# Sixteen probability buffers in place of twelve for the eight-wide attentions of a decoder

## The chip, the cores and the metric

The kernel runs on the eight cores of one Trainium2 chip. Each of four sequences belongs to a pair of cores. The number that counts is the device time of the slowest core, in microseconds (us). Three runs of the kernel before gave 1100.94, 1115.4 and 1150.11 us, a median of 1115.4 us. One further execution was profiled and took 1106.5 us; every row below is from it. On a core the engines are TensorE (PE; PEld is its weight load), VectorE (DVE), ScalarE (ACT), GpSimd (POOL) and SyncE (SP).

## The reference, cut to what matters

Four decoder layers run on x of 4 x 512 x 128, each with a self attention, a cross attention to 77 context rows and a feed-forward part, each behind a layer norm and added to x. The attentions come in two widths. Six of them have 16 heads of width 8 (eight-wide); three have heads of width 64. The change concerns the eight-wide ones alone:

```
L0_attn    512 keys, causal, ALiBi      x = x + softmax(q k' / sqrt(8) + bias) v Wo
L0_xattn   77 context keys, relu**2 in place of exp
L1_attn    512 keys, all of them
L2_attn    first 512 keys, causal, grouped keys (called L2_attn_g), then a window of 32 keys (L2_attn_l)
L3_xattn   77 context keys
```

For every head and every tile of 128 keys, the kernel computes p = exp(scale * (k q' - guard)), where the guard is the row maximum, and then adds v' p into the output of that head. A row of ones beside v gives the sum by which the output is divided. The array p (128 keys x up to 512 queries, float32) is the probability buffer of which this document speaks.

## The kernel before, in words

The program is a list of thirteen sublayers (L0_attn, L0_xattn, L0_ffn, L1_attn and so on), one after the other on all engines. In an eight-wide attention every engine walks through the same list of steps, which `plan_quads` writes out:

- **score** (L1480, with a mask at L1483): PE multiplies queries with keys into one of two PSUM banks; DVE takes the row maximum from it (L1623, into guard_thin). Score n waits until maximum n - 2 is taken.
- **guard**: PE turns the maxima of two heads (L1499), and ACT (L1694) and DVE (L1631) copy one row each into the operand q_heads.
- **expo** (L1531, with a mask at L1534; in causal stages an idle product, L550, stands ahead of it): PE multiplies keys with queries into one of two other PSUM banks, and ACT takes the exponential into a probability buffer (L1730). Expo n waits on PE until exponential n - 2 is done.
- **value** (L1568): for a quad of four heads and one tile of keys, PE multiplies four probability buffers with v, each in 32 columns of the array. 
- **lift** (L1706) copies a finished bank to SBUF, then PE rearranges it (L1583) and DVE divides.

The order comes in slots of four expos: two of the even pair of heads of a quad and two of the odd pair, which for 512 keys (four tiles) runs two slots behind the even pair. So the four buffers of a quad and tile are written over three slots, and the value step for them stands in the slot after, behind its second expo. There are 64 expos and 16 value steps in each of L0_attn, L1_attn and L2_attn_g. In L2_attn_l two tiles go together (32 expos, odd pair one slot behind), and L0_xattn and L3_xattn have 16 expos.

Buffer number n of the exponentials is `probs(n)`: four of them are the tensor p, the others lie in the large tensor v beyond the values themselves, from column MORE_P on. `probs_free` makes ACT (DVE in L0_xattn) wait until the value step that reads the buffer's last contents is done; `used` holds the number of that value step for each expo. In the rows below an exponential into p reads "p<-ps" and one into the tensor v "v<-ps".

Of the kernel before, what the change touches and what calls it, by code (L numbers as in the profile page):

```python
# [18 lines left out]
B, N, D = 4, 512, 128  # L19
# [372 lines left out]

THIN_V, CTX_V, MORE_P = 16 * 32, 8 * 1024, 4096
BIG_V, BIG_O = 5 * 16 * 128 + 128, 8 * N
LOCAL = 128 + STRIP
RING, KEYS = 6, N + 128
# [277 lines left out]
class Attention:  # L676
# [300 lines left out]
    def probs(self, n):  # L977

        co = self.sub.core
        if self.wide or n % 12 < 4:  # L980
            return co.p[:, n % (4 if self.wide else 12), :]
        at = MORE_P + (n % 12 - 4) * N
        return co.v[:, at:at + N]

    def probs_free(self, e, n):

        if self.wide and n >= 4:
            e.wait_ge(self.sub.s["valued"], n - 3)
        elif not self.wide and n >= 12:
            e.wait_ge(self.sub.s["valued"], self.used[self.order[n - 12]])  # L990

    def places(self, tiles):
        at, out = 0, []
# [1529 lines left out]
```

## Time and profile before

| | |
|---|---|
| three runs | 1100.94, 1115.4, 1150.11 us, median 1115.4 |
| the profiled execution | 1106.5 us |
| span of its slowest core (core 3) | 1104.7 us |
| span of its fastest core (core 1) | 1080.2 us |
| PE busy on core 3 | 945.3 us, 86% |
| DVE, ACT busy | 624.5 us (57%), 505.1 us (46%) |

A row of a timeline has the start in us, the duration in us, the engine, the line, the operation with output and input tile, the shapes, and a count when several follow each other. In square brackets stands how long the engine was idle before it and on what that ended. Durations of PE rows overlap, since products are pipelined. In a row of groups by line stand the busy time and the mean duration in ns, and behind the second bar the idle time before these instructions and what ended it. In a windows row the numbers are the length of the stretch, the busy time of each engine with its count of instructions, the mean TensorE clock that was granted (1.00 is 2.4 GHz, 0.50 is 1.2 GHz), the share of the DMA engines and GB/s.

### The profile page before, as it was taken

The page shows a single profiled execution, that of the slowest core. Times are in us where ns is not written, and L with a number is a line of the kernel's source. Part 1 is how long each engine was busy: PE and PEld are TensorE (multiplying, and loading weights), DVE is VectorE, ACT ScalarE, POOL GpSimd, SP SyncE. Part 2 cuts the span into 40 slices and gives each one's busy share as a digit, 9 for nine tenths or more (in the row PEclk, how much of TensorE's full clock was granted, in tenths as well). Part 3 has the DMA queues.
Part 4 walks back from the last instruction along what each step waited for, and adds up shares of the span by engine and source line. Part 5 has one row for each costly group of instructions (what it writes and reads, how often), then busy time and mean ns, then how long its engine had stood idle before and what let it go on. Part 6 is the DMA issues. An engine that isn't in the chain of part 4 may idle for free. (4 is left out here: it accounts for less than half of the span.)

```text
span 1104.7 us, 13654 instructions; the slowest of 8 cores (1080.2 to 1104.7 us)
## 1 busy us (share of the span) xinstructions
PE 945.3 (86%) x4829; PEld 572.7 (52%) x4829; DVE 624.5 (57%) x1390; ACT 505.1 (46%) x1018; POOL 39.9 (4%) x53
## 2 busy tenths in 40 slices
PE   2988888989878888999987878879879988889988
PEld 1554535644324344455653544458445654677657
DVE  2654374667442656776546752675657645685434
ACT  1344362344352476665522444235437524774432
POOL 3000000000000200000011000000200000001000
PEclk9898997977698999999999899989989998899689
DMA  4000100010000000000000000100000020001200
GB/s 126 1 1 1 68 13 29 11 67 1 0 1 12 11 1 0 1 1 1 1 31 30 1 1 1 52 1 2 8 1 1 1 79 32 1 1 41 122 1 6
DMA packets 3488, 20.88 MB, mean 19 GB/s; under 512 B 657, under 2 KB 1118, under 8 KB 2654
## 3 DMA queue, kind: packets, MB, share of 16 engines
q1 hardware_dynamic: 3422, 20.02, 5.3%
q8 instruction: 40, 0.66, 0.2%
q14 instruction: 26, 0.21, 0.1%
HBM read 19.88 MB, written 0.13 MB: 18 GB/s over the span
## 5 line engine op out<-in xcount | busy, mean ns | idle before, releaser
L550 PE MATMUL ps<-idle,identity_b 128*128 128x512 bf16 (+1 forms) x607 | 178.3, 378 | 34.9 <-ACT v L1730 12.6
L1730 ACT ACTIVATE p<-ps 128x512 f32<-128x512 f32 (+6 forms) x244 | 125.6, 526 | 161.0 <-PE ps L1528 94.3
L1623 DVE TENSOR_REDUCE guard_thin<-ps 128x1 f32<-128x512 f32 (+4 forms) x256 | 120.3, 495 | 97.9 <-PE ps L1483 66.0
L1552 PE MATMUL ps<-p,v 128*128 128x512 f32 (+5 forms) x368 | 149.5, 505 | 0.0
L1531 PE MATMUL ps<-q_heads,k_parts 128*128 128x512 f32 (+4 forms) x288 | 119.2, 436 | 14.5 <-ACT v L1730 8.1
L550 PEld LDWEIGHTS ps<-idle,identity_b 128*128 128x128 bf16 x607 | 60.6, 104 | 107.8 <-issue 36.9
L1526 PE MATMUL ps<-q_high,k_both 128*128 128x512 f32 (+4 forms) x184 | 109.4, 595 | 2.5 <-DVE q_low L1637 2.4
L1480 PE MATMUL ps<-k_parts,q_heads 128*128 128x512 f32 (+4 forms) x256 | 107.9, 442 | 3.8 <-DVE guard_thin L1623 3.3
L1730 ACT ACTIVATE v<-ps 128x512 f32<-128x512 f32 (+5 forms) x148 | 66.7, 473 | 89.2 <-PE ps L1568 61.2
L1623 DVE TENSOR_REDUCE guard_wide<-ps 128x1 f32<-128x512 f32 (+1 forms) x128 | 81.6, 655 | 18.2 <-PE ps L1480 12.3
L1531 PEld LDWEIGHTS ps<-q_heads,k_parts 128*128 128x128 f32 x288 | 60.8, 212 | 50.0 <-ACT v L1730 25.4
L1552 PEld LDWEIGHTS ps<-p,v 128*128 128x128 f32 (+1 forms) x368 | 66.2, 194 | 13.6 <-ACT p L1730 3.4
L1480 PE MATMUL ps<-k_both,q_high 128*128 128x512 f32 (+1 forms) x128 | 65.1, 514 | 9.3 <-DVE guard_wide L1623 3.3
L1655 DVE RECIPROCAL sums<-sums 128x128 f32<-128x128 f32 x64 | 60.7, 948 | 20.1 <-ACT sums L1710 19.5
L1480 PEld LDWEIGHTS ps<-k_parts,q_heads 128*128 128x128 f32 x256 | 55.5, 218 | 21.8 <-DVE guard_thin L1623 13.1
L1528 PE MATMUL ps<-q_low,k_high 65*128 65x512 f32 (+4 forms) x184 | 65.6, 357 | 0.0
L1568 PE MATMUL ps<-v 128*32 128x512 f32 (+4 forms) x352 | 57.0, 513 | 0.0
L1669 DVE RECIPROCAL sums<-ps 128x128 f32<-128x128 f32 x18 | 17.2, 953 | 66.2 <-PE ps L1583 66.0
L1347 DVE TENSOR_TENSOR k_both<-ps,k_both 64x512 fp32r<-64x512 f32 (+1 forms) x56 | 32.2, 575 | 33.2 <-ACT k_both L1314 32.3
L1526 PEld LDWEIGHTS ps<-q_high,k_both 128*128 128x128 f32 x184 | 36.0, 196 | 26.6 <-issue 19.5
L650 ACT ACTIVATE small<-small 128x4 f32<-128x4 f32 (+1 forms) x17 | 3.5, 205 | 100.2 <-DVE small L622 87.4
L1528 PEld LDWEIGHTS ps<-q_low,k_high 65*128 65x128 f32 x184 | 35.8, 195 | 23.1 <-issue 23.1
(337 smaller groups left out, 1586.6 us busy)
## 6 DMA issues: line engine op xcount, KB each, us to landing
gate_up<-in_L_ffn_gate_up SPq DMA_DIRECT2D x1, 2816.0 KB, 15.0
weights_odd<-in_L_ffn SPq DMA_DIRECT2D x1, 2135.0 KB, 8.8
weights_odd<-in_L_attn SPq DMA_DIRECT2D x1, 2113.0 KB, 7.9
weights_odd<-in_L_xattn SPq DMA_DIRECT2D x1, 2050.0 KB, 7.8
weights_odd<-in_L_ffn SPq DMA_DIRECT2D x1, 1540.0 KB, 8.6
weights_odd<-in_L_xattn SPq DMA_DIRECT2D x1, 1359.0 KB, 5.7
weights_even<-in_L_xattn SPq DMA_DIRECT2D x1, 832.5 KB, 5.6
weights_odd<-in_L_attn_g SPq DMA_DIRECT2D x1, 816.5 KB, 4.1
```

Source lines behind the costliest of these rows:

```text
L550: e.matmul(self.ps[:, bank, 0:wide], self.identity_b[:, :], self.idle[:, 0:wide], start=True, stop=True, skip_group_check=True)
L1347: e.tensor_tensor(low, self.pair_source(kind)[rows, 0:n], high, ALU.subtract).then_inc(s["low"], 1)
L1480: last = e.matmul(bank[:, at:at + m], q[r, qc + qt * 128:qc + qt * 128 + 128], k[r, kc:kc + m], start=True, stop=mask is None, skip_group_ ...
L1526: e.matmul(bank, co.k_both[:, kc:kc + 128], co.q_high[:, qc:qc + m], start=True, stop=False, skip_group_check=True)
L1528: last = e.matmul(bank, co.k_high[0:65, kc:kc + 128], co.q_low[0:65, qc:qc + m], start=False, stop=mask is None, skip_group_check=True)
L1531: last = e.matmul(bank, co.k_parts[:, kc:kc + 128], co.q_heads[:, qc:qc + m], start=True, stop=mask is None, skip_group_check=True)
L1552: last = e.matmul(ps[:, VALUE_BANK + g % 2, first:first + m], co.v[0:keys, self.v_cols(pos, t)], self.probs(n)[0:keys, place], start=opens ...
L1568: last = e.matmul(co.ps[STRIP * i:STRIP * i + STRIP, VALUE_BANK + q // 2, first:first + m], co.v[:, self.v_cols(4 * q + i, t)], self.probs ...
L1623: last = e.tensor_reduce(g[:, qt:qt + 1], bank[:, i * LOCAL:i * LOCAL + m], AX.X, ALU.max, negate=True)
L1655: link(e.reciprocal(sums, sums))
L1669: link(e.reciprocal(sums, moved))
L1730: e.activation(self.probs(n)[0:keys, 0:m], bank, ACT.Exp, scale=self.scale).then_inc(s["probs"], 1)
```

## The change

Eight-wide attentions go through 16 probability buffers rather than 12. The context values move 512 columns up in v (CTX_V from 8192 to 8704), and the buffers beyond the first four begin at column 2176 rather than 4096, right behind the values of the four key tiles (4 x 512 columns and a margin). Twelve buffers of 512 columns end at 8320. The wide attentions keep four buffers. Nothing is computed in another way, and no tensor grows.

```diff
-THIN_V, CTX_V, MORE_P = 16 * 32, 8 * 1024, 4096
+THIN_V, CTX_V, MORE_P, THIN_P = 16 * 32, 8704, 2176, 16
...
     def probs(self, n):
 
         co = self.sub.core
-        if self.wide or n % 12 < 4:
-            return co.p[:, n % (4 if self.wide else 12), :]
-        at = MORE_P + (n % 12 - 4) * N
+        if self.wide or n % THIN_P < 4:
+            return co.p[:, n % (4 if self.wide else THIN_P), :]
+        at = MORE_P + (n % THIN_P - 4) * N
         return co.v[:, at:at + N]
 
     def probs_free(self, e, n):
 
         if self.wide and n >= 4:
             e.wait_ge(self.sub.s["valued"], n - 3)
-        elif not self.wide and n >= 12:
-            e.wait_ge(self.sub.s["valued"], self.used[self.order[n - 12]])
+        elif not self.wide and n >= THIN_P:
+            e.wait_ge(self.sub.s["valued"], self.used[self.order[n - THIN_P]])
```

The first place is ACT in L1_attn, from its fifth exponential to its twentieth. The names in brackets are the semaphores that a row waits for: expo says that PE has filled the bank, valued that a value step is done. Before:

```order
L1730 ACTIVATE v<-ps 128x512 [waits expo_even] x5
L1226 ACTIVATE q_heads<-ps 32x512 [waits projected_even]
L1226 ACTIVATE q_heads<-ps 32x512
L1694 ACTIVATE q_heads<-ps 1x512 [waits guard_turned_even]
L1730 ACTIVATE v<-ps 128x512 [waits expo_even] x3
L1730 ACTIVATE p<-ps 128x512 [waits valued_even,expo_even]
L1226 ACTIVATE k_parts<-ps 128x512 [waits projected_even]
L1730 ACTIVATE p<-ps 128x512 [waits valued_even,expo_even] x3
L1730 ACTIVATE v<-ps 128x512 [waits valued_even,expo_even]
L1694 ACTIVATE q_heads<-ps 1x512 [waits guard_turned_even]
```

And now:

```order
L1730 ACTIVATE v<-ps 128x512 [waits expo_even] x5
L1226 ACTIVATE q_heads<-ps 32x512 [waits projected_even]
L1226 ACTIVATE q_heads<-ps 32x512
L1694 ACTIVATE q_heads<-ps 1x512 [waits guard_turned_even]
L1730 ACTIVATE v<-ps 128x512 [waits expo_even] x4
L1226 ACTIVATE k_parts<-ps 128x512 [waits projected_even]
L1730 ACTIVATE v<-ps 128x512 [waits expo_even] x3
L1730 ACTIVATE p<-ps 128x512 [waits valued_even,expo_even]
L1694 ACTIVATE q_heads<-ps 1x512 [waits guard_turned_even]
```

The instructions stand in the same order. The first exponential that waits for a value step was the thirteenth and is now the seventeenth, and from then on each waits for the value step of the buffer sixteen rather than twelve expos back.

The second place is PE in L1_attn around one value step. The order of PE's work is the same before and after, apart from the buffers that the value step reads. Before:

```order
L1568 MATMUL ps<-v 32x512 [waits probs_even]
L1568 MATMUL ps<-v 32x512
L1568 MATMUL ps<-p,v 32x512 x2
L1531 MATMUL ps<-q_heads,k_parts 128x512 [waits guarded_even,probs_even]
L1480 MATMUL ps<-k_parts,q_heads 128x512 [waits maximum_even]
```

And now:

```order
L1568 MATMUL ps<-p,v 32x512 [waits probs_even]
L1568 MATMUL ps<-p,v 32x512
L1568 MATMUL ps<-v 32x512 x2
L1531 MATMUL ps<-q_heads,k_parts 128x512 [waits guarded_even,probs_even]
L1480 MATMUL ps<-k_parts,q_heads 128x512 [waits maximum_even]
```

The expo behind the value step (L1531) waits for an exponential (probs) in both. What that exponential in turn waits for is what the first place shows. POOL and SP have the same rows before and after.

## Rows read from the trace of the kernel before

**Rows 1.** The page, busy time of each engine with its share and count.
```profile
PE 945.3 (86%) x4829; PEld 572.7 (52%) x4829; DVE 624.5 (57%) x1390; ACT 505.1 (46%) x1018; POOL 39.9 (4%) x53
```

**Rows 2.** Who waited for the value products, L1568: us, times.
```profile
  ACT v L1730: 61.2, 24
  ACT p L1730: 26.1, 12
```

**Rows 3.** Groups by line, 250.3 to 346 us, core 3: PE's expos in L1_attn.
```profile
L1531 PE MATMUL ps<-q_heads,k_parts 128*128 128x512 f32 x64 | 34.4, 550 | 12.4 <-ACT v L1730 7.8 <-ACT p L1730 4.6
```

**Rows 4.** Groups by line, core 3, 45.3 to 121.2 us: PE's row ahead of expos, L0_attn.
```profile
L550 PE MATMUL ps<-idle,identity_b 128*128 128x256 bf16 x63 | 18.0, 286 | 9.8 <-ACT v L1730 6.3 <-ACT p L1730 3.4
```

**Rows 5.** Groups by line, core 3, 622.6 to 693.1 us: the same in L2_attn_g.
```profile
L550 PE MATMUL ps<-idle,identity_b 128*128 128x256 bf16 x63 | 17.8, 283 | 9.9 <-ACT v L1730 6.3 <-ACT p L1730 3.4
```

**Rows 6.** Timeline of core 3 in L1_attn, one slot of four expos.
```profile
276.10 0.50 PE L1531 MATMUL ps<-q_heads,k_parts 128*128 128x512 f32 x1 [0.78 <-ACT v L1730]
277.34 0.50 PE L1531 MATMUL ps<-q_heads,k_parts 128*128 128x512 f32 x1 [0.50 <-ACT v L1730]
...
279.28 1.07 PE L1568 MATMUL ps<-v 128*32 128x512 f32 x8
280.48 2.27 ACT L1730 ACTIVATE v<-ps 128x512 f32<-128x512 f32 x4 [2.00 <-PE ps L1568]
281.12 0.50 PE L1531 MATMUL ps<-q_heads,k_parts 128*128 128x512 f32 x1 [0.78 <-ACT v L1730]
```

**Rows 7.** Timeline of PE in L2_attn_g, four value steps running: expo behind each.
```profile
661.97 0.28 PE L550 MATMUL ps<-idle,identity_b 128*128 128x256 bf16 x1 [0.67 <-ACT v L1730]
...
666.03 0.28 PE L550 MATMUL ps<-idle,identity_b 128*128 128x256 bf16 x1 [0.57 <-ACT p L1730]
...
671.07 0.28 PE L550 MATMUL ps<-idle,identity_b 128*128 128x256 bf16 x1 [0.46 <-ACT v L1730]
...
675.44 0.28 PE L550 MATMUL ps<-idle,identity_b 128*128 128x256 bf16 x1 [0.78 <-ACT v L1730]
```

**Rows 8.** Groups by line in L1_attn, 250.3 to 346 us: maxima and exponentials.
```profile
L1623 DVE TENSOR_REDUCE guard_thin<-ps 128x1 f32<-128x512 f32 x52 | 34.8, 690 | 28.1 <-PE ps L1480 27.7
...
L1730 ACT ACTIVATE v<-ps 128x512 f32<-128x512 f32 x40 | 22.3, 594 | 28.7 <-PE ps L1568 23.4 <-PE ps L1531 4.6
...
L1730 ACT ACTIVATE p<-ps 128x512 f32<-128x512 f32 x24 | 13.5, 596 | 19.0 <-PE ps L1568 11.6 <-PE ps L1531 7.2
```

**Rows 9.** Waits of PE before the first held exponential, core 3, 250.3 to 275.
```profile
PE ps L1480 <- DVE guard_thin L1623: 0.8, 2, 0.6
```

**Rows 10.** Timeline of PE on core 1 in L1_attn after the last score.
```profile
314.99 0.99 PE L1531 MATMUL ps<-q_heads,k_parts 128*128 128x512 f32 x2 [0.19 <-ACT p L1730]
```

**Rows 11.** Windows of core 3: L0_attn, L1_attn, L2_attn_g.
```profile
45.30:121.20 75.90, 63.89 (x466) 39.23 (x467) 32.23 (x64) 35.16 (x81) 0.00 (x0) 0.93 0.00 1
...
250.30:346.00 95.70, 81.06 (x293) 33.68 (x293) 42.36 (x63) 44.44 (x81) 0.00 (x0) 0.77 0.00 1
...
622.60:693.10 70.50, 58.16 (x459) 36.04 (x458) 32.04 (x64) 33.74 (x79) 0.00 (x0) 0.98 0.00 1
```

**Rows 12.** Windows of core 1: the same stages.
```profile
42.90:115.40 72.50, 60.05 (x467) 37.03 (x468) 32.11 (x64) 35.18 (x82) 0.00 (x0) 1.00 0.00 1
...
244.60:329.20 84.60, 68.51 (x292) 28.90 (x293) 42.25 (x63) 44.45 (x81) 0.00 (x0) 0.94 0.00 1
...
606.00:675.40 69.40, 56.88 (x459) 35.32 (x458) 32.03 (x64) 33.63 (x78) 0.00 (x0) 1.00 0.00 1
```

**Rows 13.** Spans and granted clock of two cores.
```profile
core 1: 1080.2 us, clock 0.954
...
core 3: 1104.7 us, clock 0.924
```

**Rows 14.** Windows of core 3 in L1_attn around a fall of the clock.
```profile
278.00:282.00 4.00, 3.22 (x17) 1.25 (x16) 2.07 (x4) 1.90 (x4) 0.00 (x0) 1.00 0.00 0
...
286.00:290.00 4.00, 3.22 (x12) 0.84 (x12) 2.07 (x3) 0.97 (x2) 0.00 (x0) 0.50 0.00 0
```

## The prediction

> **What bounds the kernel now.** I read the page first: PE is busy 86% of the span, DVE 57%, ACT 46% [rows 1]. The program is one chain of sublayers, so a wait counts where PE, the busiest engine, stands still for it. Next I asked who waits for the value products: ACT does, for 61.2 + 26.1 = 87.3 us, in 24 + 12 = 36 places [rows 2]. Thirty-six is three stages of twelve. It fits the order of steps: in a stage with four key tiles a buffer is written up to 14 expos before the value step that frees it stands in PE's list, so with twelve buffers exponentials 16, 20, 24 and so on need a value step that PE only reaches one or two expos later. Counting through the slots, this holds for twelve value steps in each of L0_attn, L1_attn and L2_attn_g. In L2_attn_l the span is 10 expos, and the two context attentions have only 16, so there twelve buffers are enough.
>
> Most of ACT's 87.3 us costs nothing, since PE works meanwhile. What costs is shown by the waits of PE for ACT in the three stages: 7.8 + 4.6 = 12.4 us in L1_attn [rows 3], 6.3 + 3.4 = 9.7 in L0_attn [rows 4] and again 9.7 in L2_attn_g [rows 5], 31.8 us together. One slot shows how [rows 6]: PE does eight value products from 279.28 us, ACT has sat idle for 2.00 us and starts its held exponential at 280.48, and PE's next expo, which needs that exponential's bank back, starts at 281.12, 0.78 us after PE fell idle. The slot before began at 276.10, so a slot lasts 5.02 us, of which PE waits 1.28.
>
> **The change, part by part.**
>
> *The wait behind the value step goes.* With sixteen buffers the same counting gives a value step that PE has issued at least two expos earlier, for every expo. So the exponential runs while PE does value products, and the expo behind them finds it done. In L1_attn that is 12 x 0.78 = 9.4 us [rows 6]. In the causal stages the tiles differ in width, so the wait goes through 0.67, 0.57, 0.46 and 0.78 us [rows 7], 2.48 us for four value steps and 7.4 for twelve; L0_attn waits as long in all as L2_attn_g [rows 4, 5], so I take 7.4 there too. Together: -24.2 us.
>
> *The second waits.* What is left of the 31.8 us is 7.6 us, waits like the 0.50 us at 277.34 [rows 6]. They arise while ACT works off its held exponentials together with a copy into q_heads. Without the backlog some vanish, but two banks still tie PE to ACT. I take half: -3.8 us, with 0 and -7.6 as the bounds.
>
> *New waits.* The next limits are DVE and the two banks. A full slot without PE's waits is 5.02 - 1.28 = 3.74 us. DVE needs four maxima of 0.69 us [rows 8] and half a copy, about 3.1; ACT needs 2.27 us for four exponentials [rows 6]. So neither becomes the bound, but PE will catch up with them in places. The nearest rows are of two kinds. Before the first held exponential PE waited for DVE for 0.8 us [rows 9], over some three value steps, or 0.25 a step: 36 x 0.25 = 9 us at the most of it, less in causal stages, whose maxima are narrower; the waits of this kind that the later slots already have are not counted again, which leaves me at +6. The other end is the late part of the stage, where nothing but expos and value steps stands in PE's list and a pair of expos waits 0.19 us for ACT [rows 10]; with two pairs a slot, 36 x 0.38 = 13.7 us. The bounds are 0 and +13.7; I take +6, which is nearer to the first kind since most slots have scores in them.
>
> *Where the buffers lie.* The addresses move, the shapes and the engines do not. The kernel before has exponentials into p at 596 ns and into v at 594 ns [rows 8], so I cost this at nothing; nothing else in v is live in these stages. L0_xattn and L3_xattn lose a wait that was over before it was asked. No DMA is moved, and POOL's fills are as before.
>
> Direct sum: -24.2 - 3.8 + 6 = -22 us; best -31.8, worst -24.2 + 13.7 = -10.5.
>
> *The granted clock.* The cores run one program, yet core 3 took 1104.7 us at a mean clock of 0.924 and core 1 took 1080.2 at 0.954 [rows 13]. Stage by stage: L0_attn 75.9 us at 0.93 against 72.5 at 1.00, L1_attn 95.7 at 0.77 against 84.6 at 0.94, L2_attn_g 70.5 at 0.98 against 69.4 at 1.00 [rows 11, 12]: 3.4 + 11.1 + 1.1 = 15.6 us of the 24.5 lie in just the three stages with the waits. In L1_attn the clock stood at 1.00 while PE was busy 3.22 of 4 us, and 8 us on it was at 0.50 [rows 14]. If PE has fewer gaps it should be held at 2.4 GHz more of the time. I take 6 of the 15.6 us, well under half, because the time is that of the slowest of eight cores, all of which would have to gain; the bounds are 0 and -15.6, and a loss is the second rival.
>
> The Trainium skill, "TensorE: Matmul & The Clock Gate" (the section on what matters for kernels), says that a long enough pause between bursts of matmuls drops the clock and steady work keeps it. By that, pauses of 0.8 us would not have cost it, and the change would give nothing here: the sum would end at the direct part. The trace speaks against the strict reading, since the clock fell in L1_attn after 4 us in which PE was busy for 3.22, with waits of the size of 0.78 us [rows 6, 14].
>
> **Sum.** 1106.5 - 22 - 6 = 1078.5, so I say 1079 us. This stands on the profiled execution (1106.5; its span is 1104.7). That lies between the fastest run (1100.94) and the median (1115.4), so against the median the gain would look larger by 9 us.
>
> **The rivals.**
>
> 1. *The direct part alone.* The waits go and the clock stays as it was on the slowest core: 1106.5 - 22 = 1084.5, some 1084 to 1091. For it: the slowest of eight cores decides, and waits are only one of the things that thin out PE's work in L1_attn, where DVE is also waited for [rows 9]. Chance 0.22.
> 2. *Slower: the denser stages get less clock.* PE at 1.2 GHz takes twice as long for a product, and this overrides what the waits gave. From [rows 11, 12] a unit of mean clock is worth 11.1/0.17 = 65 us in L1_attn, 3.4/0.07 = 49 in L0_attn and 1.1/0.02 = 55 in L2_attn_g. Were all three to fall to 0.50 throughout, it would cost 0.27 x 65 + 0.43 x 49 + 0.48 x 55 = 65 us, against 22 gained: 1150 us. It decides where the loss passes 22 us, that is where the mean clock of the three stages falls from about 0.88 by 0.13; at half of the worst case the time is 1117. Against it: no row here shows a fall of the clock while PE was busy all of the time; the fall that I show came behind a stretch with gaps [rows 14]. Chance 0.05, of which 0.02 beyond 2%. The same page of the Trainium skill (its note on the peak-current limit) says that dense matmuls on three or more cores of a die bring down the die's clock; this is the mechanism that could do it, and no stretch that I rest on shows it.
> 3. *The waits move.* PE reaches a limit of DVE or ACT in nearly every slot, most of the second waits stay, and only 10 to 15 us are left: 1091 to 1102. For it: DVE needs 3.1 of the 3.74 us of a slot, and its maxima come in bursts behind two banks. Chance 0.13.
> 4. *The clock is won back wholly* on every core: 1106.5 - 22 - 15.6 = 1069, with the second waits gone too 1060. Chance 0.08.
> 5. *The change does not free PE.* If ACT were held by something else in those places, nothing would move: 1106. Rows 6 speak against it, since ACT starts 0.13 us after the eight products should have ended. Chance 0.02.
>
> **How the numbers follow.** The forecast, 1072 to 1084, has chance 0.50. The range must leave out no more than 2 in 10: low end 1106.5 - 31.8 - 15.6 = 1059; the high end takes in the direct worst case without any clock, 1106.5 - 10.5 = 1096, with 2 us for the scatter of runs, 1098. What a measurement of this kernel can tell from no change is about 2%, 22 us, so the line is at 1084.4. Faster by more: the forecast (0.50), rival 4 (0.08) and the edge of rival 1 (0.02), 0.60. Within 2%: the rest of rival 1 (0.20), rival 3 (0.13), rival 5 (0.02) and the mild half of rival 2 (0.03), 0.38. Slower by more: 0.02.
>
> **What would show it.** The value products should have released ACT for almost nothing instead of 87.3 us. PE's waits for ACT in the three stages should be under 12 us instead of 31.8; the 0.78 us behind a value step should be absent, and the expo should start within 0.1 us of the last product. On one core or another L0_attn, L1_attn and L2_attn_g should take some 66, 77 to 88 and 63 us instead of 72.5 to 75.9, 84.6 to 95.7 and 69.4 to 70.5. PE's waits for DVE at L1480 and L1499 should have grown by under 10 us. The mean clock of L1_attn on the slowest core should lie above 0.77. All other stages should keep their length within a microsecond or two. The prediction is wrong if the waits are gone and the stages are not shorter by their sum, which would mean that DVE or the clock took it back.

## The result

The changed kernel took 1062.88 us (median of four runs, 1058.33 to 1081.32), against 1110.47 us of the kernel before (1100.94 to 1150.11, four runs). The ratio is 0.9585, 95% interval 0.9475 to 0.9695: faster by some 46 us. The ratios leave out slow executions, here 1081.32 and 1150.11 us, which come now and then whatever the kernel. The forecast was 1079 us, its likeliest stretch 1072 to 1084 and its range 1059 to 1098: the time lies in the range and below that stretch. The direction and the mechanism hold; the size was put too small.

The page of the changed kernel, busy time by engine, from its profiled execution (1062.25 us, slowest core 0 with a span of 1060.4):

```profile
PE 934.1 (88%) x4829; PEld 575.0 (54%) x4829; DVE 624.1 (59%) x1390; ACT 509.2 (48%) x1018; POOL 39.9 (4%) x53
```

It answers to [rows 1]: the same counts on every engine, in 44 us less. Then the row of who waited for the value products (us, times), core 0:

```profile
  ACT o L1706: 9.0, 11
```

The 87.3 us in which exponentials waited for value products [rows 2] are not smaller but absent; only the copies of finished banks still wait. The groups by line for PE's expos in L1_attn, and for the idle product ahead of them in L0_attn and L2_attn_g:

```profile
L1531 PE MATMUL ps<-q_heads,k_parts 128*128 128x512 f32 x63 | 28.6, 467 | 1.3 <-ACT v L1730 0.9 <-ACT p L1730 0.3
```
```profile
L550 PE MATMUL ps<-idle,identity_b 128*128 128x256 bf16 x63 | 17.3, 276 | 0.6 <-ACT v L1730 0.5
```
```profile
L550 PE MATMUL ps<-idle,identity_b 128*128 128x256 bf16 x63 | 17.4, 276 | 0.6 <-ACT v L1730 0.5
```

PE's idle time ahead of expos fell from 12.4, 9.8 and 9.9 us [rows 3 to 5] to 1.3, 0.6 and 0.6. A window of each part of the program on core 0 says where the time went (columns as in [rows 11]; the first row is the start, then L0_attn, what lies between, L1_attn, what lies between, L2_attn_g, the rest):

```profile
0.00:44.30 44.30, 22.90 (x93) 12.34 (x93) 18.74 (x51) 9.74 (x20) 11.27 (x27) 0.96 0.30 79
44.30:105.90 61.60, 58.52 (x467) 36.84 (x467) 32.20 (x64) 36.70 (x81) 0.00 (x0) 1.00 0.00 1
105.90:235.10 129.20, 112.58 (x583) 67.59 (x582) 79.58 (x245) 51.13 (x98) 0.00 (x0) 0.88 0.13 40
235.10:306.00 70.90, 66.89 (x292) 29.83 (x293) 41.80 (x63) 45.17 (x81) 0.00 (x0) 0.93 0.00 1
306.00:583.80 277.80, 243.94 (x936) 135.06 (x934) 178.15 (x345) 137.61 (x255) 17.31 (x16) 0.98 0.03 9
583.80:642.20 58.40, 55.33 (x457) 35.05 (x456) 31.94 (x64) 34.88 (x78) 0.00 (x0) 1.00 0.00 1
642.20:1060.40 418.20, 373.94 (x2014) 258.27 (x2013) 241.71 (x560) 194.01 (x409) 11.33 (x10) 0.88 0.07 23
```

The parts of the kernel before that are no stage of the change, on its slowest core 3:

```profile
0.00:45.30 45.30, 23.57 (x93) 12.74 (x94) 18.80 (x51) 9.75 (x21) 11.26 (x27) 0.92 0.28 78
121.20:250.30 129.10, 112.47 (x583) 67.56 (x581) 79.59 (x245) 51.02 (x98) 0.00 (x0) 0.88 0.11 40
346.00:622.60 276.60, 242.96 (x934) 134.76 (x933) 178.14 (x345) 137.33 (x254) 17.30 (x16) 0.98 0.03 9
693.10:1104.70 411.60, 363.20 (x2014) 248.73 (x2012) 241.31 (x560) 193.64 (x408) 11.32 (x10) 0.93 0.06 23
```

With [rows 11] that makes, slowest core against slowest core: L0_attn 75.9 to 61.6 (-14.3), L1_attn 95.7 to 70.9 (-24.8), L2_attn_g 70.5 to 58.4 (-12.1), and for the other parts -1.0, +0.1, +1.2 and +6.6; together -44.3 us, which is the difference of the spans. The last part is longer with the same counts of instructions (the records of PEld and ACT differ by one) at a clock of 0.88 rather than 0.93; what lay behind that comes further down. Against core 1 of the kernel before, which had nearly the same clock in all three stages (1.00, 0.94, 1.00, [rows 12]), the stages lost 72.5 - 61.6 = 10.9, 84.6 - 70.9 = 13.7 and 69.4 - 58.4 = 11.0 us. So 35.6 us are direct, and 15.6 us are clock that core 3 had lost and no core loses now.

### The profile page after: what moved, and what is told of

It is laid out like the page before. It is cut to its first block and busy times, and to the rows that moved or that the text cites. A ratio compares the mean times of both kernels' runs of the same rounds, so it can differ in the third digit from the quotient of the medians.

```text
span 1060.4 us, 13630 instructions; the slowest of 8 cores (1045.8 to 1060.4 us)
## 1 busy us (share of the span) xinstructions
PE 934.1 (88%) x4829; PEld 575.0 (54%) x4829; DVE 624.1 (59%) x1390; ACT 509.2 (48%) x1018; POOL 39.9 (4%) x53
## 5 line engine op out<-in xcount | busy, mean ns | idle before, releaser
L1730 ACT ACTIVATE p<-ps 128x512 f32<-128x512 f32 (+5 forms) x212 | 111.7, 534 | 131.1 <-PE ps L1528 91.7
L1552 PE MATMUL ps<-p,v 128*128 128x512 f32 (+5 forms) x368 | 151.8, 514 | 0.0
L1531 PE MATMUL ps<-q_heads,k_parts 128*128 128x512 f32 (+4 forms) x288 | 112.5, 412 | 3.3 <-ACT v L1730 1.2
L1730 ACT ACTIVATE v<-ps 128x512 f32<-128x512 f32 (+4 forms) x180 | 83.1, 476 | 56.5 <-PE ps L1534 37.9
L1480 PE MATMUL ps<-k_parts,q_heads 128*128 128x512 f32 (+4 forms) x256 | 103.0, 423 | 4.2 <-DVE guard_thin L1623 3.6
L1552 PEld LDWEIGHTS ps<-p,v 128*128 128x128 f32 (+1 forms) x368 | 69.4, 203 | 13.9 <-ACT p L1730 3.4
L1480 PE MATMUL ps<-k_both,q_high 128*128 128x512 f32 (+1 forms) x128 | 67.1, 529 | 9.2 <-DVE guard_wide L1623 3.3
L1531 PEld LDWEIGHTS ps<-q_heads,k_parts 128*128 128x128 f32 x288 | 57.8, 203 | 30.6 <-ACT v L1730 14.8
L1655 DVE RECIPROCAL sums<-sums 128x128 f32<-128x128 f32 x64 | 60.7, 948 | 21.2 <-ACT sums L1710 20.6
L1480 PEld LDWEIGHTS ps<-k_parts,q_heads 128*128 128x128 f32 x256 | 52.6, 206 | 23.8 <-DVE guard_thin L1623 15.5
L1568 PE MATMUL ps<-v 128*32 128x512 f32 (+4 forms) x432 | 52.9, 472 | 2.2 <-DVE v L1644 1.6
L1347 DVE TENSOR_TENSOR k_both<-ps,k_both 64x512 fp32r<-64x512 f32 (+1 forms) x56 | 32.1, 574 | 34.2 <-ACT k_both L1314 33.3
```

The source lines that it names most:

```text
L1347: e.tensor_tensor(low, self.pair_source(kind)[rows, 0:n], high, ALU.subtract).then_inc(s["low"], 1)
L1480: last = e.matmul(bank[:, at:at + m], q[r, qc + qt * 128:qc + qt * 128 + 128], k[r, kc:kc + m], start=True, stop=mask is None, skip_group_ ...
L1531: last = e.matmul(bank, co.k_parts[:, kc:kc + 128], co.q_heads[:, qc:qc + m], start=True, stop=mask is None, skip_group_check=True)
L1552: last = e.matmul(ps[:, VALUE_BANK + g % 2, first:first + m], co.v[0:keys, self.v_cols(pos, t)], self.probs(n)[0:keys, place], start=opens ...
L1568: last = e.matmul(co.ps[STRIP * i:STRIP * i + STRIP, VALUE_BANK + q // 2, first:first + m], co.v[:, self.v_cols(4 * q + i, t)], self.probs ...
L1655: link(e.reciprocal(sums, sums))
```

## The experiments

All were timed beside the kernel before (median 1103.4 us in both groups of runs). "Stages" below are L0_attn, L1_attn, L2_attn_g.

**1. The new places with the old wait.** The buffers lie as in the changed kernel, sixteen of them, but ACT waits as with twelve.

```diff
-        elif not self.wide and n >= THIN_P:
-            e.wait_ge(self.sub.s["valued"], self.used[self.order[n - THIN_P]])
+        elif not self.wide and n >= 12:
+            e.wait_ge(self.sub.s["valued"], max(self.used[self.order[n - 12]], self.used[self.order[n - 16]] if n >= 16 else 0))
```

> Sixteen buffers at the new places, but ACT still waits for the value step of the exponential twelve back (and of the one sixteen back). Theory A (the wait alone gave the gain): as the kernel before, about 1105 us, PE's waits for ACT in L0_attn, L1_attn, L2_attn_g about 10, 12 and 10 us, L1_attn 85 to 96 us. Rival B (something in the new places of the buffers or fewer bank meetings in SBUF gave part of it): clearly below 1095 us, with products or exponentials shorter than before.

Measured: 1103.59 us, ratio 1.0004 (0.9991 to 1.0018). Windows of L1_attn on cores 0 and 5:

```profile
246.99:331.61 84.62, 68.52 (x293) 28.90 (x294) 42.24 (x63) 44.45 (x81) 0.00 (x0) 0.94 0.00 1
```
```profile
246.70:342.35 95.65, 81.03 (x293) 33.61 (x293) 42.33 (x63) 44.48 (x81) 0.00 (x0) 0.77 0.00 1
```

These are two lengths of the kernel before, 84.6 and 95.7 us [rows 11, 12]. Theory A holds and rival B falls: where the buffers lie is worth nothing that the interval shows, and the wait accounts for the gain. The 0.77 came on three of eight cores here and on five of eight in the kernel before.

**2. Fourteen buffers.** The same edit as the change with one number less.

```diff
-THIN_V, CTX_V, MORE_P, THIN_P = 16 * 32, 8704, 2176, 16
+THIN_V, CTX_V, MORE_P, THIN_P = 16 * 32, 8704, 2176, 14
```

> Fourteen buffers. Theory A (what counts is whether the value step stands ahead of the expo in PE's own list): no expo needs a value step behind it, twelve need the one directly ahead, which costs nothing since PE does it first: as with sixteen, ratio to the kernel before about 0.96, PE's waits for ACT under 3 us in all. Rival C (slack counts, each buffer more gives a piece): about half way, 1080 us, with some 0.3 us of wait behind each value step.

Measured: 1057.29 us, ratio 0.9582 (0.9568 to 0.9596), the same as with sixteen (0.9585). Stages on core 0:

```profile
44.23:105.85 61.62, 58.55 (x467) 36.85 (x468) 32.13 (x64) 36.68 (x81) 0.00 (x0) 1.00 0.00 1
...
235.03:305.93 70.90, 66.88 (x293) 29.87 (x294) 41.77 (x63) 45.10 (x81) 0.00 (x0) 0.93 0.00 1
...
583.72:642.23 58.51, 55.45 (x458) 35.11 (x457) 31.94 (x64) 34.89 (x78) 0.00 (x0) 1.00 0.00 1
```

Each is within about 0.1 us of the changed kernel. Two of the four new buffers do all of it; rival C, by which slack counts, falls. By theory A what decides is whether the value step stands ahead of the expo in PE's own list, and the step between twelve and fourteen lies where that count puts it.

**3. Thirteen buffers.** The same with 13.

> Thirteen buffers: in each of the three stages twelve exponentials (17, 21, 25 and so on) still need a value step one expo later in PE's list, against twenty-four with twelve buffers. Theory A: the expo behind the value step waits for the exponential before the held one, which is free, so its wait is gone, but the next expo waits for the held one; since that stands one product and one score later, about 0.3 to 0.5 us of the 0.78 remain, 36 times: 1075 to 1085 us. Rival C (gradual with slack): about 1090 us. Rival D (any value step that is late costs the whole wait): as before, 1105 us.

Measured: 1068.88 us, ratio 0.9689 (0.9665 to 0.9713). The stages took 63.5, 74.1 and 60.7 us on core 0, so the thirteenth buffer brings 9.0, 10.5 and 8.7 us of the direct gain and the fourteenth 1.9, 3.2 and 2.2 us. The form is theory A's, rivals C and D are out, but the time lies below its 1075 to 1085 us: I had put the rest of the wait too high. Late in L1_attn, where only expos and value steps are left, PE on core 0 did this:

```profile
305.30 0.51 PE L1531 MATMUL ps<-q_heads,k_parts 128*128 128x512 f32 x1
...
306.15 0.99 PE L1531 MATMUL ps<-q_heads,k_parts 128*128 128x512 f32 x2 [0.34 <-ACT v L1730]
...
307.34 0.50 PE L1531 MATMUL ps<-q_heads,k_parts 128*128 128x512 f32 x1 [0.20 <-ACT v L1730]
...
307.77 1.06 PE L1568 MATMUL ps<-v 128*32 128x512 f32 x8
...
308.77 0.49 PE L1531 MATMUL ps<-q_heads,k_parts 128*128 128x512 f32 x1
```

The expo behind the value step starts at once, the next one waits 0.34 us: a slot lasts 308.77 - 305.30 = 3.47 us. With twelve buffers, on core 1 of the kernel before, it was 321.71 - 317.76 = 3.95:

```profile
317.76 0.99 PE L1531 MATMUL ps<-q_heads,k_parts 128*128 128x512 f32 x2 [0.78 <-ACT v L1730]
...
321.71 0.99 PE L1531 MATMUL ps<-q_heads,k_parts 128*128 128x512 f32 x2 [0.78 <-ACT v L1730]
```

**4. Twelve buffers, the value step one expo earlier in the list.** It now stands behind the slot's first expo, which is ahead of its second, in place of behind the second.

```diff
-                if i == 1:
+                if i == 0:
                     while waiting:
```

> Twelve buffers, but each value step stands ahead of the third... that is ahead of the slot's second expo instead of behind it (one expo earlier). Theory A: exponential 16 then needs a value step one expo later in PE's list rather than two, as with thirteen buffers, and the value step itself still finds its exponentials done, but for the last one of the slot before, finished about 0.6 us after its product: part of the gain, 1075 to 1095 us. Rival E (the value step then waits for the last exponential as long as the expo waited before): no gain, 1105 us, with waits of PE at L1568 of 0.3 us or more each.

Measured: 1082.29 us, ratio 0.9807 (0.9789 to 0.9825); stages 67.8, 81.1 and 63.6 us on core 0 at 0.97, 0.92 and 1.00. It is the gain of position without a buffer, 21 us, within theory A's 1075 to 1095; the interval lies clear of no change, though not wholly beyond 2%. Rival E is partly true: the idle time of PE ahead of value products over the whole program was

```profile
  ACT p L1730: 5.3, 10
  ACT v L1730: 4.3, 12
```

9.6 us in 22 places, 0.44 us each, where the kernel before had 2.9 us in 6 places on core 3. The value step came so early that it waited for its own inputs.

**5. Sixteen buffers in L1_attn alone.** L0_attn and L2_attn_g keep the wait of experiment 1.

```diff
+        elif not self.wide and n >= 12 and self.sub.key != "L1_attn":
+            e.wait_ge(self.sub.s["valued"], max(self.used[self.order[n - 12]], self.used[self.order[n - 16]] if n >= 16 else 0))
         elif not self.wide and n >= THIN_P:
```

> Sixteen buffers, but only L1_attn waits by sixteen; L0_attn and L2_attn_g still wait for the value step twelve back. Theory A (stages are independent, each gains its own waits): L1_attn 71 us, L0_attn 72.5 and L2_attn_g 69.4 us at a clock of 1.00, so about 1103 - 14 - 4 (share of the clock in L1_attn on the slowest core) = 1085 us. Rival F (the stages gain only together, or the clock moves the loss from L1_attn into its neighbours): a time above 1092 with a longer L0_ffn, L1_xattn or L2_attn_g.

Measured: 1080.81 us, ratio 0.9777 (0.9741 to 0.9813), 4 us better than expected; the gain is clear, though not wholly beyond 2%. On core 0:

```profile
43.91:116.47 72.56, 60.09 (x466) 37.04 (x467) 32.12 (x64) 35.20 (x81) 0.00 (x0) 1.00 0.00 1
...
245.07:315.90 70.83, 66.81 (x293) 29.80 (x294) 41.74 (x63) 45.11 (x81) 0.00 (x0) 0.93 0.00 1
...
592.76:661.87 69.11, 56.82 (x458) 35.28 (x457) 31.96 (x64) 33.62 (x78) 0.00 (x0) 1.00 0.00 1
```

Each stage takes what its own wait makes of it. All eight cores had L1_attn at 0.93 to 0.96, while L0_attn, which kept its wait, was at 0.93 and 76 us on cores 3 and 4. Rival F falls as to the time; the part behind L1_attn was longer on two cores, 282.5 us on core 4 and 279.7 on core 2, against 276.9 on the others.

**6. The gaps filled rather than removed.** The kernel before, with three idle products behind twelve of the sixteen value steps of L1_attn. In the kernel before, twelve of the sixteen have a gap of 0.78 us behind them. On cores 1 and 6, whose rows follow, four such gaps are left here and eight are filled, and PE's waits at L1531 fell from 13.2 us (core 1 of the kernel before) to 7.0.

```diff
         last.then_inc(s["valued"], 1)
+        if self.sub.key == "L1_attn" and q != 2:
+            if q == 3:
+                e.wait_ge(s["lifted"], 1)
+            co.keep_warm(e, 3, VALUE_BANK + (q < 2))
```

> The kernel before with twelve buffers, and in L1_attn three idle products of 512 columns behind twelve of the sixteen value steps, in the time in which PE waited 0.78 us for the held exponential. No wait of the data is taken away. Theory G (the low clock of L1_attn on most cores comes from the gaps behind the value steps): L1_attn 84 to 86 us at a clock of 0.92 or more on all eight cores, none at 95.7 us; slowest core 1090 to 1097 us. Rival H (the gaps do not matter to the clock, the phase in which a core starts does): some cores still at 0.77 and 95 us or longer, 1103 us or more.

Measured: 1102.59 us, ratio 0.9987 (0.9971 to 1.0003). L1_attn on cores 1 and 6, with the part behind it:

```profile
248.12:337.98 89.86, 80.62 (x328) 32.87 (x329) 42.15 (x63) 44.45 (x81) 0.00 (x0) 0.89 0.00 1
337.98:620.84 282.86, 249.27 (x936) 136.98 (x935) 178.06 (x345) 137.36 (x254) 17.31 (x16) 0.96 0.03 9
```
```profile
247.63:332.67 85.04, 76.26 (x328) 31.95 (x329) 42.16 (x63) 44.49 (x81) 0.00 (x0) 0.96 0.00 1
332.67:610.55 277.88, 244.78 (x936) 135.60 (x935) 178.04 (x345) 137.22 (x253) 17.31 (x16) 0.98 0.03 9
```

No core had 0.77 or 95 us; all eight lay at 0.89 to 0.96 and 85.0 to 90.0 us. Eight of sixteen core profiles with the whole gaps (kernel before and experiment 1) had 0.77. None of the eight here had it, and none of the 56 of the changed kernel and of experiments 2 to 5, 7 and 8, where the gaps are shorter or gone; the lowest there was 0.88. So the gaps belong to the cause of the deep fall, as theory G says. But G's numbers missed: most cores had 0.89 rather than 0.92, and the idle products lengthened the stage (90.0 us at 0.89 on core 0, where core 5 of the kernel before had 87.6 at 0.89). On five of the eight cores (0 to 4) the part behind it took 282.6 to 282.9 us instead of 276.6. That needs no idle products to happen: cores 5 and 7 of the kernel before, which have none there, also had 0.89 in L1_attn and 281.6 us behind it.

```profile
243.30:330.90 87.60, 72.47 (x292) 31.28 (x293) 42.34 (x63) 44.44 (x81) 0.00 (x0) 0.89 0.00 1
330.90:612.50 281.60, 247.71 (x935) 136.30 (x934) 178.03 (x345) 137.38 (x255) 17.31 (x16) 0.96 0.03 9
```

The sum of the two parts is what counts: 90.0 + 282.6 = 372.6 us on core 0 here, and 95.7 + 276.6 = 372.3 on core 3 of the kernel before. In time rival H was right.

**7. No idle products in the causal stages.** From the changed kernel:

```diff
-                if self.pattern in ("causal", "local"):
+                if self.pattern == "local":
                     co.keep_warm(e, 1, EXPO_BANK + n % 2, 256)
```

> The changed kernel without the idle product of 256 columns ahead of each expo in L0_attn and L2_attn_g (64 each). They stood in stages with gaps; now PE is nearly always busy there. Theory I (they are now pure cost, 256 columns at 2.4 GHz being about 0.11 us of PE): 2 x 64 x 0.11 = 14 us less, some 1044 us, at an unchanged clock of 1.00 in both stages. Rival J (without them the clock falls, or PE only waits for DVE's maxima instead): no gain or a loss, 1055 to 1075 us, with a clock under 0.95 in those stages or more waits of L1480 for guard_thin.

Measured: 1057.47 us, ratio 0.9577 (0.9545 to 0.9610). Both stages on core 0:

```profile
44.88:104.56 59.68, 56.01 (x403) 34.16 (x404) 32.20 (x64) 36.47 (x81) 0.00 (x0) 1.00 0.01 1
...
584.36:641.13 56.77, 53.09 (x394) 32.59 (x394) 32.01 (x64) 34.52 (x78) 0.00 (x0) 1.00 0.01 1
```

The stages are 1.9 and 1.7 us shorter at a clock of 1.00, where theory I asked for 7 each; 128 products cost 3.6 us, 0.03 us apiece. The ratio does not tell it from fourteen or sixteen buffers. The clock did not fall and the waits for maxima hardly grew (2.1 to 2.3 us in L0_attn), so rival J has the outcome but not the reason. The timeline of the changed kernel (core 0, L0_attn) shows that the next product starts 0.04 us after the idle one, far inside its row of 0.28 us:

```profile
81.09 0.28 PE L550 MATMUL ps<-idle,identity_b 128*128 128x256 bf16 x1
81.13 0.31 PE L1531 MATMUL ps<-q_heads,k_parts 128*128 128x128 f32 x1
```

Why the two can lie so close stays open.

**8. No idle products ahead of any expo.** L2_attn_l's go too.

```diff
-                if self.pattern in ("causal", "local"):
-                    co.keep_warm(e, 1, EXPO_BANK + n % 2, 256)
```

> As the run without idle products in the causal stages, and without the 32 of L2_attn_l too. Theory I: 32 x 0.11 = 3.5 us less again, if PE is the bound there. Rival J: L2_attn_l waits for DVE, whose maxima of 160 columns come two at a time, so no further gain.

Measured: 1055.94 us, ratio 0.9567 (0.9539 to 0.9596), the lowest median of all, though within the interval of experiments 2 and 7. It is not shown to beat the change.

## Why the prediction was right, and where it was too small

**The wait behind the value step** (-24.2 us) was the right mechanism in the right places. Experiments 1, 2 and 5 show it: the wait alone, at the threshold that counting gives (a buffer lives 14 expos), stage by stage. The stages themselves came out shorter than the 66, 77 to 88 and 63 us that the prediction named as its signs: 61.6, 70.9 and 58.4.

**The second waits** I halved to -3.8 us, with -7.6 as the bound. Most were a consequence of the first: of 32.1 us idle time ahead of expos, 2.5 are left, so, net of the new ones below, 5.1 of the 7.6 went.

**New waits** (+6 us) was the step that failed most plainly. Next to none came. The waits of PE in L1_attn of the changed kernel, core 0:

```profile
PE ps L1480 <- DVE guard_thin L1623: 1.2, 3, 0.6
PE ps L1531 <- ACT v L1730: 0.9, 2, 0.5
PE ps L1499 <- DVE guard_thin L1623: 0.9, 1, 0.9
```

In the kernel before, the same view of core 1, which had a like clock, gave for DVE:

```profile
PE ps L1499 <- DVE guard_thin L1623: 1.2, 2, 0.9
PE ps L1480 <- DVE guard_thin L1623: 1.2, 3, 0.6
```

The waits for DVE went from 2.4 to 2.1 us. The term took its price from the first 25 us of the stage, where core 3 waited 0.8 us for DVE [rows 9], and spread it over all value steps; but at L1480 those 0.8 us were all that core 3 waited in the whole stage. That the value step gives DVE a pause of 1 us to catch up is my reading and not shown by a run. The other kind of new wait did come, in a few places: late in L1_attn, where only expos and value steps are left, PE on core 0 of the changed kernel waited 0.28, 0.46 and 0.46 us for ACT. These are 1.2 of the 1.3 us that are left there, and the bound of 13.7 us was far off.

**What idle time does not show** was missing from the sum. One slot of the changed kernel in L1_attn, core 0, PE:

```profile
284.53 1.07 PE L1568 MATMUL ps<-v 128*32 128x512 f32 x8
285.53 0.50 PE L1531 MATMUL ps<-q_heads,k_parts 128*128 128x512 f32 x1
285.87 0.40 PE L1480 MATMUL ps<-k_parts,q_heads 128*128 128x512 f32 x1
286.10 0.39 PE L1531 MATMUL ps<-q_heads,k_parts 128*128 128x512 f32 x1
...
289.07 0.50 PE L1531 MATMUL ps<-q_heads,k_parts 128*128 128x512 f32 x1
```

A slot lasts 289.07 - 285.53 = 3.54 us, where I had 5.02 - 1.28 = 3.74. From the value products to the expo behind them it is now 1.00 us and was 1.84 [rows 6]: 0.84 less, though the row before said 0.78 idle. From the first score behind it to the second expo it is 286.10 - 285.87 = 0.23 us. In [rows 6] the first expo started at 276.10 and the second at 277.34, 1.24 apart with 0.50 shown as idle; now they are 0.57 apart, 0.67 less. My reading is that products in flow overlap each other's ends, and a product behind a wait cannot, while its row counts as busy: the expo at 285.53 lasts 0.50 us and the score behind it starts after 0.34. It adds up on core 1 of the kernel before, whose waits in L1_attn (us, times, longest) were

```profile
PE ps L1531 <- ACT v L1730: 8.1, 14, 0.8
PE ps L1531 <- ACT p L1730: 5.1, 7, 1.6
```

13.2 us, of which 1.2 are left, while the stage lost 13.7 at a like clock: 1.7 us in this stage that PE's waits for ACT did not hold, of which 0.3 are the waits for DVE. In all three the direct sum is 24.2 + 5.1 + 0 and some 6 us more, 35.6, where I had 22 and a best case of 31.8.

**The granted clock** I put at 6 of 15.6 us, and in the three stages all 15.6 came. No core of the changed kernel has L1_attn at 0.77, nor L0_attn below 1.00. The same holds for L0_attn in experiments 2, 3, 7 and 8, 40 core profiles in all with at least thirteen buffers; where L0_attn had its whole gaps (kernel before, experiments 1, 5 and 6), 7 of 32 lay below 1.00. Experiment 6 shows that the gaps have a part in the deep fall; what else sets the clock of a stage it does not show. The reason for taking under half, that all eight cores would have to gain, did not hold: all eight had 0.93 or 0.94 in L1_attn and 1.00 in the other two stages.

The prediction read the fall itself too simply. On core 3 of the kernel before, PE had no gap at all from 281.2 to 286 us (4.80 of 4.80 us busy), and the clock fell inside that stretch:

```profile
282.00:284.00 2.00, 2.00 (x8) 1.14 (x6) 1.19 (x2) 0.75 (x2) 0.00 (x0) 0.90 0.00 0
284.00:286.00 2.00, 2.00 (x8) 1.31 (x7) 1.36 (x2) 0.00 (x0) 0.00 (x0) 0.50 0.00 0
```

The gaps of 0.78 us lay before it, the last one ending at 281.12. So this fall ties the clock to gaps by what came earlier, not by what PE did when it fell; the counts over the cores are the better evidence.

The Trainium skill, "TensorE: Matmul & The Clock Gate" (the section on what matters for kernels), says that a long enough pause between bursts of matmuls drops the clock. Read strictly, that gave no clock gain, and the measured 15.6 us speak against that reading: the longest wait of PE in L1_attn was 1.1 us on core 3 and 1.6 on core 1.

**The rest of the program** I expected within a microsecond or two. That step failed: the last part took 6.6 us more on the slowest core, at a clock of 0.88. Cores 0 and 1 had 418.2 and 418.4 us there, the other six 406.7 to 413.3. The windows of 893 to 978 us show the difference, first core 0, then core 2:

```profile
893.00:978.00 85.00, 82.35 (x483) 66.41 (x481) 54.96 (x108) 51.88 (x116) 3.63 (x4) 0.81 0.09 29
```
```profile
893.00:978.00 85.00, 77.72 (x497) 61.68 (x499) 57.81 (x117) 53.10 (x121) 3.63 (x4) 0.94 0.15 53
```

On core 0 this is no mean of 0.50 and 1.00: cut in four, the window has 0.81 in each part, and from 871 to 1030 us the clock was never above 0.81. Core 1 shows the same; no other core of this execution does, and neither does any core in the profiles of the kernel before and of the eight experiments. It is therefore not shown to come of the change. Against core 2, which lost no time so, it cost 418.2 - 406.7 = 11.5 us. With the 1.2 us and the start it is why 51.2 us of gain in the stages became 44.3 in the span.

**The rivals.** The one on the other side, less clock for denser stages, did not occur in the three stages: L0_attn and L2_attn_g ran at 1.00 with PE busy 95% of the time. In the last part of cores 0 and 1 something like it did occur, with 0.81. The Trainium skill, "TensorE: Matmul & The Clock Gate" (the note on the peak-current limit), says that dense matmuls on three or more cores of a die take the whole die to 13/16 of the clock. The level agrees, 0.81; but cores 2 and 3 of the same die (cores 0 to 3) had 0.94 and 0.93 in the same window, and what set it off is not shown. The nearest rival was the fourth, the clock won back wholly (1069, or 1060 with the second waits gone too), and it had a chance of 0.08.

## What to carry to other kernels

Count a buffer's life in the order in which the freeing engine issues its work: if the step that frees it stands behind the step that needs it, every such place costs a round trip through two engines, and buffers beyond what that life needs buy nothing (fourteen did what sixteen do). When such a wait goes, expect more than its idle time: most waits of the backlog go with it, the stage shrinks by more than its rows of idle time (13.7 us for 12.0 in L1_attn), and stretches at the lower clock may end. One place earlier in the list brought 21 us and one buffer more 34; the first has its end where the step waits for its own inputs.

## What the runs showed of the hardware that was not expected

Filling eight of the twelve gaps with idle products kept the clock of L1_attn from 0.77 on all eight cores and gained nothing: 1102.59 us against 1103.38. Five cores had some 6 us more in the part behind it, as had the two cores of the kernel before whose L1_attn was at 0.89. An idle product of 256 columns ahead of an expo cost 0.03 us of the stage's time, where its row says 276 ns busy. One kernel with one order of work has three lengths of a stage, 84.6, 87.6 and 95.7 us, at granted clocks of 0.94, 0.89 and 0.77, on the cores of one execution. And two cores of one die ran for some 160 us with a granted clock of at most 0.81, while the other two did not.
